# Spline cells of the new edge attributes: inside the attention score pass instead of behind it

## What was changed

The separate stage goes. Its instructions run inside the score pass for 32 columns (four groups) at a time: in the second group of each turn of the loop, VectorE first does the four groups before, and the last four are done behind the last score. Each instruction works on 32 columns instead of 1,664. The two plain copies become multiplications by 1.0, and the last of them is waited for as well.

```diff
+        cell = [ph.sb(f"cell_{s}", [P, DEEP * GRP]) for s in ("pos", "i0", "frac")]
...
+                def cells_of(t):
+                    steps = Steps(dve, steps_c, CELL_STEPS * t)
+                    slots = bass.ds(t * DEEP * GRP, DEEP * GRP)
+                    cell_records(nc, steps, att2[:, slots, :], node[:, slots], index[:, slots],
+                                 *(a[:, :] for a in cell))
...
                 def group(t, b):
                     n = DEEP * t + b
+                    if b == 1 and is_group(t - 1):
+                        cells_of(t - 1)
...
                 score(groups - 1, DEEP - 1, groups // DEEP)
+                cells_of(groups // DEEP - 1)
...
-def cell_records(nc, g, ph, block, att, node, index, made):
-    pos, i0, frac = (ph.sb(n, [P, NC]) for n in ("pos", "i0", "frac"))
...
+CELL_STEPS = 22
+def cell_records(nc, steps, att, node, index, pos, i0, frac):
+    steps(nc.vector.tensor_scalar(node, node, 150.0, None, ALU.mult))
+    for d, scale in ((0, 1.0), (1, 15.0), (2, 3.0)):
+        steps(nc.vector.tensor_scalar(pos, att[:, :, d], float(KS - 1), None, ALU.mult))
+        cell_of(nc, steps, pos, i0, frac)
+        nc.vector.tensor_scalar(att[:, :, d], frac, 1.0, None, ALU.mult)
+        steps(nc.vector.scalar_tensor_tensor(out=node, in0=i0, scalar=scale, in1=node, op0=ALU.mult, op1=ALU.add))
+        if d == 0:
+            steps(nc.vector.tensor_scalar(i0, i0, 2.0, 73.0, ALU.is_ge, ALU.mult))
+            steps(nc.vector.tensor_tensor(node, node, i0, ALU.add))
+    steps(nc.vector.tensor_scalar(index, node, 1.0, None, ALU.mult))
...
-                with Phase(nc, "cellrec") as pr, nc.Block() as block:
-                    cell_records(nc, g, pr, block, att2, node[:, :], rec[:, :, ROWC].bitcast(I32), pr.sem("made"))
```

More of the change, by code:

```diff
@@ L1300, in buffer_of, with attention_scores @@
     return (b - back) % DEEP, t + 1 if b >= back else t
-def attention_scores(nc, g, rec, tmap, table, fse, fdt, attn, lgs, mx, att2, node):
+def attention_scores(nc, g, rec, tmap, table, fse, fdt, attn, lgs, mx, att2, node, index):
     groups = NC // GRP
@@ L1328, in attention_scores @@
                                 "am_ready", "am_turned", "reduced", "steps", "steps_m", "made"))
-        ident_made = ph.sem("ident_made")
+        ident_made, steps_c = ph.sem("ident_made"), ph.sem("steps_c")
+        cell = [ph.sb(f"cell_{s}", [P, DEEP * GRP]) for s in ("pos", "i0", "frac")]
         started, begun = ph.sem("started"), ph.sem("begun")
@@ L1432, in highest @@
                               ALU.max)
+                def cells_of(t):
[3 more added lines that the diff above has]
+                                 *(a[:, :] for a in cell))
+                    assert steps.n == CELL_STEPS
                 def group(t, b):
                     n = DEEP * t + b
+                    if b == 1 and is_group(t - 1):
+                        cells_of(t - 1)
                     if is_group(n - 2):
@@ L2736, in program @@
                 attention_scores(nc, g, rec, tmd, table_fst, fse, fdt[:, :, :], attn[:, :], lgs, mx[:, :, :], att2,
-                                 node[:, :])
-                with Phase(nc, "cellrec") as pr, nc.Block() as block:
-                    cell_records(nc, g, pr, block, att2, node[:, :], rec[:, :, ROWC].bitcast(I32), pr.sem("made"))
+                                 node[:, :], rec[:, :, ROWC].bitcast(I32))
             att = sb("att0", [LO, NT, D + 1], F32, c1)
```

## The computation

```python
# attention
e = leaky_relu(fs[src] + fd[dst], 0.2)
logits = sum(e * attn)
m = segment_max(logits, dst)
...
# spline convolution
new_pseudo = clip(pseudo + t[col] - t[row], 0.0, 1.0)
pos = new_pseudo * (KS - 1)                       # KS = 5
i0 = clip(floor(pos), 0, KS - 2)
frac = pos - i0
```

## Baseline

| what | value |
|---|---|
| median of three runs | 22198.24 us (22196.01 to 22200.29) |
| the profiled execution | 22216.75 us, span 22215.0 us |
| first and last gather issue of the score pass | 15597.3 us and 17700.1 us |
| VectorE busy between 16600 and 17000 us | 267.70 us of 400 |
| GpSimd busy between 16600 and 17000 us | 303.68 us of 400 |
| VectorE's waits for gathered rows between 17600 and 17740 us | 35.8 us in 10 waits, the longest 5.0 us |

### Its profile

One profiled execution on the slowest core, in us unless ns is written; L12 is line 12 of the kernel. 1 busy time (PEld: TensorE's weight loads), 2 busy tenths in 40 slices (PEclk: granted clock), 3 DMA queues, 4 the chain that ended last, 5 costly groups with the idle time before them and its releaser, 6 DMA issues. The chain is left out here.

```text
span 22215.0 us, 270540 instructions
## 1 busy us (share of the span) xinstructions
PE 12099.6 (54%) x63839; PEld 11116.8 (50%) x63840; DVE 13404.3 (60%) x36506; ACT 2057.2 (9%) x4623; POOL 16024.1 (72%) x16546
## 2 busy tenths in 40 slices
PE   2222666667775555666644433334666599763333
PEld 2222666667774444666644433334555499332333
DVE  8887777777776777555433322222666655437888
ACT  0000111111110111000000000000122122220000
POOL 5777677757776777777667767775677677777776
PEclk7656666655557888555555555555555555555555
DMA  5000300011112111111200020001111211677888
GB/s 193 3 3 3 122 15 15 13 34 41 41 41 49 51 54 52 36 39 40 34 15 14 14 15 13 13 13 10 30 30 29 26 31 28 201 238 241 262 261 228
DMA packets 906059, 1437.51 MB, mean 65 GB/s; under 512 B 415170, under 2 KB 604057, under 8 KB 879758
## 3 DMA queue, kind: packets, MB, share of 16 engines
q0 software_dynamic: 608256, 803.77, 15.9%
q1 hardware_dynamic: 297511, 630.68, 9.3%
HBM read 854.70 MB, written 586.40 MB: 65 GB/s over the span
## 5 line engine op out<-in xcount | busy, mean ns | idle before, releaser
L1846 POOL DMA_INDIRECT cell_s<-hold x1664 | 1659.7, 997 | 664.3 <-issue 570.5
L2225 POOL DMA_INDIRECT cells<-toc_pay,toc_at x1664 | 1638.8, 985 | 661.6 <-issue 517.6
L899 POOL DMA_INDIRECT cheb11p_rows<-table,hold x1664 | 1579.6, 949 | 643.4 <-issue 453.3
L2414 POOL DMA_INDIRECT msgs<-msg_out,msg_at x1632 | 1609.6, 986 | 592.7 <-issue 516.6
L827 POOL DMA_INDIRECT rec_d<-wide,recs x1664 | 1636.6, 984 | 552.3 <-issue 525.3
L899 POOL DMA_INDIRECT cheb12p_rows<-table,hold x1664 | 1575.9, 947 | 561.3 <-issue 453.9
L1883 POOL DMA_INDIRECT sum_rows<-corners,cells x1664 | 1576.6, 947 | 540.0 <-issue 493.3
L1373 POOL DMA_INDIRECT att_rows<-table_fst,att_at x1664 | 1592.3, 957 | 513.4 <-issue 509.6
L899 POOL DMA_INDIRECT cheb02p_rows<-table,hold x1664 | 1576.3, 947 | 515.8 <-issue 506.0
L599 POOL DMA_INDIRECT rec_s<-scats_rec,scats_at x1568 | 1559.4, 995 | 522.0 <-issue 496.1
L1966 PE MATMUL sum_sums<-acc 128*125 128x32 f32 x3328 | 737.1, 396 | 1497.5 <-issue 944.6
(11 more groups left out here) (450 smaller groups left out, 33109.2 us busy)
## 6 DMA issues: line engine op xcount, KB each, us to landing
corners<-wide SPq DMA_DIRECT2D x200, 1050.0 KB
cells<-fill_fill SPq DMA_DIRECT2D x96, 578.0 KB
msg_pay<-cells SPq DMA_DIRECT2D x204, 272.0 KB, 2.7
msgs<-fill_fill SPq DMA_DIRECT2D x208, 256.0 KB
cheb02p_msg_rows<-msgs SPq DMA_DIRECT2D x208, 256.0 KB
rec_d<-fill_fill SPq DMA_DIRECT2D x104, 304.0 KB
toc_raw<-rec_d SPq DMA_DIRECT2D x104, 304.0 KB
fse<-att_rows SPq DMA_DIRECT2D x208, 144.0 KB, 1.8
```

Source lines behind the costliest of these rows:

```text
L899: pool.indirect_dma_start(rows[b][:, c, :], None, table[:, :], bass.IndirectOffsetOnAxis(ap=at, axis=0)).then_inc(got[b], 16)
L1846: pool.indirect_dma_start(table[:, :], bass.IndirectOffsetOnAxis(ap=rows(j), axis=0), cells(j), None, bounds_check=P * NC - 1, oob_is_err= ...
L2225: pool.indirect_dma_start(cells[:, :], bass.IndirectOffsetOnAxis(ap=at[b][:, c:c + 1], axis=0), pay[b][:, c, :], None, bounds_check=P * NC ...
L2414: pool.indirect_dma_start(msgs[:, :], bass.IndirectOffsetOnAxis(ap=at[b][:, c:c + 1], axis=0), out[b][:, c, :], None, bounds_check=P * NC - 1,
```

## Measured

Run time stayed within half a per cent, up by 0.43%.

The kernel took 22296.75 us (median of five runs, 22285.57 to 22299.91) against 22198.24 us before: the ratio is 1.0043, with a 95% interval of 1.003 to 1.0057. It is 98.5 us slower, and the prediction of 22211 us, at most 22264 us, is missed.

What follows compares the result with a forecast made beforehand. GpSimd's gathers bound the pass before, VectorE after: 63 us for 51 sets, about 4 us for the last less what hides, 10 us absorbed, summed to +55 against -42, +13 us: 22211 us, between 22166 and 22264 us.

Steps and rivals of the forecast that it cites:

- the separate stage: Stage behind the attention pass, where no other engine works: removing it was to save 42 us, all on the path.
- would become the pace: In the attention pass VectorE, just inside GpSimd's gather pace before, was to overtake it; 51 sets cost some 63 us.
- the overdraft of four groups: In the attention pass, added VectorE work was to exceed its slack by about 1.2 us for four groups.
- The set: 25 added VectorE instructions on 32 columns in the pass, put at 5.6 us with the addresses.
- The steps themselves: Waited-for VectorE instructions of a set, estimated at 0.22 us each, 4.9 us for 22.
- The slack: VectorE's waits in the pass: 3.7 us for rows plus one 0.64 us score wait, 4.4 us for four groups.
- VectorE's lag: VectorE lagging the gathers was to absorb some 10 us of row waits at the end of the pass.
- The way to the slower side: Dynamic addresses and wait values cost VectorE 0.08 us each: set 7 us, pass +130 us, kernel near 22285 us; slower 0.22.

## Afterwards

### Why the prediction was wrong

The main cause of the 98.5 us: with the cell work inside, VectorE sets the pace of the attention pass, at 43.07 us for four groups (2239.5 us / 52) where the gathers had set 40.44 us (2102.8 us / 52). That is 136.7 us of a longer pass; the stage behind it that went gave back 39.5 us, and the sum of 97.2 us is what the profile shows. It is shown from three sides. After the change VectorE doesn't wait for a gathered row in the middle of the pass, while GpSimd waits for indices (67.3 us in the pass, 4.6 us before). With the cell work cut to one instruction a set, the pass was back at 2100.3 us and the kernel at 0.9976 of the time before. And with an operand of one VectorE addition put into PSUM, at the price of one more copy in each set, the gathers no longer lengthened (2.0 us over the pass in place of 94.5), yet the changed kernel was still 85.3 us slower than before.

Point by point:

- That the separate stage was worth 42 us on the path was right: 39.5 us came back, 2.8 us less, since the last set stands behind the last score.
- That VectorE would become the pace was right. The step that failed is the overdraft of four groups: 1.2 us was predicted and it is 2.63 us (43.07 - 40.44). Two terms of it were mis-sized. The set, the cell work for four groups, was put at 5.6 us and takes 6.07. The steps themselves were sized well, as the last two sets, with fixed addresses, took 5.18 and 5.17 us; the addresses taken from registers were not, as the sets with them take 0.9 us more, about half of it in four gaps of 0.15 us and half in instructions that last longer, and why these do is not shown. The slack, VectorE's waiting time in four groups, was put at 4.4 us, 0.93 us of waiting for rows in each group and 0.64 us once for TensorE; but 0.26 us of each row wait was VectorE's own: after the change, with rows always there, VectorE still stands that long ahead of each score. That leaves 3.4 us. 6.07 less 3.4 is the 2.6 us that was measured; 51 times that is 134 us.
- That VectorE's lag would save 10 us of row waits at the end of the pass failed: from the last gather to the next load it is 36.8 us, against 34.0 us without the stage. The last rows land late in either kernel: the last score began 22.7 us behind the last gather before and 22.4 us behind it after.
- The way to the slower side that the prediction named, a set of 7 us and a pass 130 us longer, is nearly what happened, mostly with the slack too small, by 1.0 us, and only in part with the set too long, by 0.5 us. The chance of 0.22 for it was too low: the forecast stood on the difference of two estimates of 4 to 6 us each, multiplied by 51, so half a microsecond on either was 25 us.
- Not foreseen at all was that VectorE's additions lengthen gathers. In the change as made it cost little, since GpSimd would have waited for VectorE instead. It decides a lighter form: with the three coordinates in one instruction a set took 3.55 us, about the slack of 3.4, and VectorE still waited for rows (14.8 us in 500), yet the kernel was only level with before (1.0002), because 55.9 us of lengthened gathers ate the gain. With the second operand of VectorE's long addition in PSUM as well it took 22147.65 us against 22189.3 us, 0.998 of the time before.

### What to carry to other kernels

Before moving work into the idle time of an engine that runs just inside another's pace, take off what of its waits is its own: a gap that ends with a landing can hold time that the engine would have spent there even with the data early (0.26 of 0.93 us a group here). Count small dependent instructions rather than elements: 25 instructions on 32 columns took 6.07 us, the same work in 13 instructions, the wider of them on 96 columns, took 3.55 us. And when an engine leaves the phase that its supplier imposed on it, look again at what its instructions now overlap.

### What the runs showed of the hardware

A gather that GpSimd issues 0.1 to 0.9 us into VectorE's addition of 1.20 us with two SBUF inputs (the score onto the masked one-hot matrix) ends 0.82 us behind that addition, wherever in this stretch it began. In the trace of the change all 154 such gathers were lengthened, by up to 0.96 us; with three coordinates at once it was all 111. Of those that started in the first 0.1 us hardly any lengthened (1 of 61 with three coordinates at once). The other 51 lengthened gathers of the change end as far behind a shorter instruction with two SBUF inputs, the multiplication by the attention weights (0.42 us). With the addition's second input in PSUM, and three coordinates at once, none of 147 lengthened. Beside the comparison of the same size, one of whose inputs lies in PSUM, no gather lengthened in any trace, though 208 gathers start within one in each. The kernel before mostly escaped this by its timing: VectorE started its score when a group's last gather landed, so 172 of the 208 additions began within 0.1 us of a gather's start, and only 21 gathers started 0.1 to 0.9 us into one. The Trainium skill, SBUF — State Buffer, section "Who interferes with whom", says that a VectorE instruction with two SBUF inputs contends with a GpSimd instruction that reads SBUF. These traces agree, as a gather takes its row numbers from an SBUF tile, and the gathers that met such an instruction ended 0.82 us behind it.

The rows of the last groups land late both before and after: the median gather lands 2.4 us after its issue, the slowest 23.1 us before and 22.7 us after, and VectorE waits 4.0 to 4.8 us before each of the last three scores. In the kernel before, the gathers' queue kept the 16 DMA engines busy 86.1% of the time for 0.89 MB between 17640 and 17723 us, and 13.3% for 1.46 MB between 16600 and 16700 us. What makes these last rows so slow was not tried.
